# Attention with folded transforms: a shorter forward transform, mixing weights multiplied into wv, and a new order of the small products

**Profiler page.** One profiled execution on the slowest core, in us unless ns is written; L12 is line 12 of the kernel. 1 busy time (PEld: TensorE's weight loads), 2 busy tenths in 40 slices (PEclk: granted clock), 3 DMA queues, 4 the chain that ended last, 5 costly groups with the idle time before them and its releaser, 6 DMA issues.

```text
span 363.6 us, 8196 instructions
## 1 busy us (share of the span) xinstructions
PE 343.1 (94%) x2463; PEld 319.5 (88%) x2464; DVE 252.2 (69%) x657; ACT 217.3 (60%) x438; POOL 169.0 (46%) x216
## 2 busy tenths in 40 slices
PE   7899999999989989999989999999999999999970
PEld 7798778778869689999988999999999999999960
DVE  4565788869799868979966665666656665567850
ACT  1432557456425557999387678667866686655450
POOL 3490611655817327178665424532454235424751
PEclk9999999999999999999999999999999999999996
DMA  8963354443523463173253233312331233112210
GB/s 279 387 202 108 102 188 163 130 131 153 183 86 111 136 194 105 47 206 61 47 119 60 16 58 58 48 16 50 58 53 16 42 44 41 30 17 31 29 14 0
DMA packets 25820, 34.70 MB, mean 95 GB/s; under 512 B 2976, under 2 KB 22336, under 8 KB 25792
## 3 DMA queue, kind: packets, MB, share of 16 engines
q0 software_dynamic: 7664, 12.67, 17.3%
q1 hardware_dynamic: 13776, 17.48, 15.2%
q10 hardware_dynamic: 4352, 4.20, 3.9%
HBM read 22.17 MB, written 12.56 MB: 96 GB/s over the span
## 4 chain that ended last, share of the span: by engine, by line
PE 76%; DMA 6%; DVE 5%; POOL 4%; issue 4%; ACT 1%; SPq 1%; DVEq 0%; ACTq 0%; POOLq 0%
PE banks L1421 8%; PE banks L1402 8%; PE banks L1420 8%; PE banks L1422 8%; PE banks L1403 8%; PE banks L1404 8%; PE banks L1230 8%; PE banks L1205 3%; PE banks L1253 3%; PE banks L1378 2%; PE banks L1399 2%; PE banks L1400 2%; DMA row_shift<-in_L_ffn_b 2%; POOL rows_by_expert L418 1%; DMA ctx_ring<-in_ctx 1%
## 5 line engine op out<-in xcount | busy, mean ns | idle before, releaser
L1420 PE MATMUL banks<-w2hi,hidden_hi 128*128 x280 | 78.9, 282 | 0.5 <-DVE hidden_lo L992 0.3
L1421 PE MATMUL banks<-w2lo,hidden_hi 128*128 x280 | 79.1, 283 | 0.0
L1422 PE MATMUL banks<-w2hi,hidden_lo 128*128 x280 | 79.1, 282 | 0.0
L1402 PE MATMUL banks<-xhat_hi,w1hi 128*128 128x256 f32 x256 | 73.8, 288 | 2.2 <-DVE rank L858 1.3
L992 DVE TENSOR_TENSOR hidden_lo<-hidden,hidden_hi 128x512 fp32r<-128x512 f32 (+1 forms) x76 | 48.6, 653 | 39.0 <-ACT hidden_hi L610 39.0
L1403 PE MATMUL banks<-xhat_lo,w1hi 128*128 128x256 f32 x256 | 72.4, 283 | 0.0
L1404 PE MATMUL banks<-xhat_hi,w1lo 128*128 128x256 f32 x256 | 72.4, 283 | 0.0
L455 POOL TENSOR_TENSOR y_gated<-y_shifted,gates_tile 128x256 f32<-128x256 f32 x35 | 31.9, 911 | 78.6 <-DVE y_shifted L1014 76.5
L464 POOL DMA_INDIRECT out<-y_gated,tokens_tile x35 | 57.4, 1641 | 15.7 <-issue 15.7
L623 ACT ACTIVATE hidden<-banks,b_tile 128x256 f32<-128x256 f32 x128 | 53.3, 467 | 17.1 <-PE banks L1404 16.7
L1420 PEld LDWEIGHTS banks<-w2hi,hidden_hi 128*128 128x128 f32 x280 | 53.2, 190 | 1.0 <-issue 1.0
(11 more groups left out here) (218 smaller groups left out, 646.1 us busy)
## 6 DMA issues: line engine op xcount, KB each, us to landing
rows_in<-rows_by_expert SPq DMA_DIRECT2D x16, 261.0 KB, 3.7
w1raw<-in_L_ffn_w POOLq DMA_DIRECT2D x4, 1024.0 KB, 6.6
w_stage<-in_L_ffn_w ACTq DMA_DIRECT2D x16, 256.0 KB, 3.0
x_ring<-in_x SPq DMA_DIRECT2D x4, 512.0 KB, 5.4
ctx_ring<-in_ctx SPq DMA_DIRECT2D x4, 512.0 KB, 4.7
residual_ring<-in_x SPq DMA_DIRECT2D x4, 512.0 KB, 7.9
out<-residual_ring SPq DMA_DIRECT2D x4, 512.0 KB, 2.6
rows_by_expert<-blank_row SPq DMA_DIRECT2D x6, 261.0 KB, 4.7
```

What stands on the lines that cost most here:

```text
L1402: mm(dst, w1hi[:, r, c, w], xhi[:, r, c, :], start=(c == 0), stop=False)
L1420: mm(dst, hh, whi, start=(h == 0), stop=False)
L1421: mm(dst, hh, wlo, start=False, stop=False)
L1422: last = mm(dst, hl, whi, start=False, stop=(h == HC - 1))
```

**Old kernel.**

| what | value |
|---|---|
| time, median of 3 runs | 365.07 us |
| the profiled execution, its own time | 365.66 us |
| its span in the profile | 363.6 us |
| TensorE (PE) busy | 343.1 us (94%) |
| VectorE (DVE) busy | 252.2 us (69%) |
| ScalarE (ACT) busy | 217.3 us (60%) |
| GpSimd (POOL) busy | 169.0 us (46%) |
| granted TensorE clock, mean | 0.99 |
| PE, DVE busy from 30 to 130 us | 98.4, 82.1 us of 100 |

**Computes.**

```python
# attention, per batch: 16 heads of 16 features
Q, K, V = layernorm(x) @ wq, ctx @ wk, ctx @ wv
corr = irfft(rfft(Q, time) * conj(rfft(K, time)))          # 512 lags
top_vals, top_idx = top_k(corr, 6)
w = softmax(top_vals)
out = sum_i w[i] * V[..., (t - top_idx[i]) % 16]           # roll within the 16 features
x = x + out @ wo
# experts
logits = layernorm(x) @ wr + br
top 2 of 4 experts; gates = softmax
x = x + sum over the chosen e of gate * (gelu(xh @ w1[e] + b1[e]) @ w2[e] + b2[e] - c[e] + sum(c))
c[e] = gelu(b1[e]) @ w2[e] + b2[e]
```

**Change tried.**

- The forward transform is taken about the half step: the second 128 rows of each half are stored mirrored in memory (x gets a mirrored copy for this, wo mirrored rows), and one fold gives four sums. Each of four 128-column tables then takes one matmul, where there were two of 128 columns and two of 256.
- The attention multiplies the mixing matrix into wv first (`mixed_wv`), then that by ctx·wo (`attend`). `ctx_wo` needs nothing of the correlation and is done for batch b+1 in step b; the one of batch 0 stands before its inverse transform.
- K of batch 0 is projected between its two forward transforms.
- Half of the normalization of x for batches 0 and 1 goes to the other engine (VectorE and ScalarE share it); folding batch 1's ctx moves from GpSimd to VectorE; loads of x and ctx for batches 2 and 3 are issued earlier.
- In the last step `unmoved` is spread anew, the load of b2 is issued before the first tiles' loads, and on VectorE the sum x + attention comes ahead of `route` in every step.

```diff
@@ TensorE @@
+SPECTRUM = [(SUM_EVEN, "F_EVEN_RE"), (DIF_EVEN, "F_EVEN_IM"), (DIF_ODD, "F_ODD_RE"), (SUM_ODD, "F_ODD_IM")]
-                        mm(quarters[:, :, 0, :], f[:, 0, w], const("F_AA"), start=True, stop=True)
-                        mm(quarters[:, :, 1, :], f[:, 1, w], const("F_AB"), start=True, stop=True)
-                        for k in range(2):
-                            last = mm(bank[:, 2 * P:4 * P], f[:, 2 + k, w],
-                                      const("F_B")[:, k * D:(k + 1) * D], start=(k == 0), stop=(k == 1))
+                        for k, (part, matrix) in enumerate(SPECTRUM):
+                            last = mm(bank[:, k * P:(k + 1) * P], f[:, part, w], const(matrix), start=True, stop=True)
...
+            def transpose_mix(b):
+                if b + 1 < B:
+                    pe.wait_ge(s_kev, 2 * b + 4)
+                pe.wait_ge(s_mix, b + 1)
+                for k in range(DC):
+                    last = nc.tensor.transpose(ps[:, ATT, k * P:(k + 1) * P], mix[:, k, :], ident)
+                last.then_inc(s_mt, 1)
...
+            def mixed_wv(b):
                 if b + 1 < B:
                     pe.wait_ge(s_prod, 2 * b + 4)
+                pe.wait_ge(s_mtc, b + 1)
+                for d in range(DC):
+                    for c in range(DC):
+                        last = mm(ps[:, ATT + 1, (d * DC + c) * P:(d * DC + c + 1) * P], wv_s[:, c, d * P:(d + 1) * P],
+                                  mixt[:, c, :], start=True, stop=True)
+                last.then_inc(s_wm, 1)
...
+            def attend(b, d):
+                pe.wait_ge(s_wmc, b + 1)
+                pe.wait_ge(s_cwoc, 2 * b + d + 1)
                 for c in range(DC):
+                    last = mm(ps[:, ATT + c, :], wm[:, d, c, :], cwo[:, d, :, :].rearrange("p a n -> p (a n)"),
+                              start=(d == 0), stop=(d == DC - 1))
                 last.then_inc(s_att, 1)
...
-            front(0)
+            front(0, (0,))
             pe.wait_ge(s_wqk, 32)
-            project(0)
+            project(0, (0,))
+            front(0, (1,))
+            project(0, (1,))
             front(1)
...
-            inverse(0, (0,))
-            pe.wait_ge(s_b1t, 1)
-            inverse(0, (1,))
             pe.wait_ge(s_wvo, 32)
+            ctx_wo(0, 0)
+            ctx_wo(0, 1)
+            inverse(0)
...
             for b in range(B):
...
+                elif b + 1 < B:
                     project(b + 1)
+                    transpose_xhat(b - 1)
+                    ctx_wo(b + 1, 0)
+                    logits(b - 1)
+                    transpose_mix(b)
+                    ctx_wo(b + 1, 1, (0,))
+                    mixed_wv(b)
+                    ctx_wo(b + 1, 1, (1,))
                 else:
                     unmoved(0)
+                    transpose_xhat(b - 1)
                     unmoved(1)
+                    logits(b - 1)
+                    transpose_mix(b)
+                    unmoved(2, range(0, 3))
+                    mixed_wv(b)
+                    unmoved(2, range(3, 6))
+                attend(b, 0)
+                attend(b, 1)
                 if b:
                     prefix(b - 1)
...
@@ VectorE @@
+            def fold(dst, a, done, n):
+                v.tensor_tensor(folding[:, 0:2, :], a[:, 0:2, :], a[:, 2:4, :], ALU.add)
+                step(v.tensor_tensor(folding[:, 2:4, :], a[:, 0:2, :], a[:, 2:4, :], ALU.subtract))
+                v.tensor_tensor(dst[:, SUM_EVEN:SUM_ODD + 1, :], folding[:, 0:4:2, :], folding[:, 1:4:2, :], ALU.add)
+                v.tensor_tensor(dst[:, DIF_EVEN:DIF_ODD + 1, :], folding[:, 0:4:2, :], folding[:, 1:4:2, :],
+                                ALU.subtract).then_inc(done, 1)
+                dve.wait_ge(done, n)
...
                     add_att(b)
-                    stats_x1(b)
                     take_in(0, 0, 0, True)
                     split_x(0, 0)
                     row_shift_first()
+                    stats_x1(b)
+                else:
+                    add_att(b)
                 if b:
                     route(b - 1)
                 split_w2(4 * b + 2)
-                if b < B - 1:
-                    add_att(b)
@@ SyncE @@
+            sp.dma_start(kb[:, :, :], b2.partition_broadcast(P)).then_inc(s_b2, 16)
             sp.wait_ge(s_table, 1)
...
-            sp.wait_ge(s_cwo, 2 * B)
-            sp.dma_start(kb[:, :, :], b2.partition_broadcast(P)).then_inc(s_b2, 16)
             x1_out(B - 1)
```

More of the change, by code:

```diff
@@ L43 @@
 _at = 0
-for _name, _n in [("F_AA", P), ("F_AB", P), ("F_B", 2 * D), ("G_RE", D), ("G_IE", D), ("G_RO", D), ("G_IO", D),
+for _name, _n in [("F_EVEN_RE", P), ("F_EVEN_IM", P), ("F_ODD_RE", P), ("F_ODD_IM", P), ("G_RE", D), ("G_IE", D), ("G_RO", D), ("G_IO", D),
                   ("IDENT", P), ("BLOCK", P), ("TRI", P), ("ONES", P), ("IOTA16", DH), ("LAG0", 1), ("NOTDC", 1),
@@ L49, with xattn_ffn_kernel @@
 NCONST = _at
-def xattn_ffn_kernel(nc, x, ctx_in, wq, wk, wv, wo, w1, b1, w2, b2, wr, br, consts, out):
+SUM_EVEN, SUM_ODD, DIF_EVEN, DIF_ODD = range(4)
+SPECTRUM = [(SUM_EVEN, "F_EVEN_RE"), (DIF_EVEN, "F_EVEN_IM"), (DIF_ODD, "F_ODD_RE"), (SUM_ODD, "F_ODD_IM")]
+def xattn_ffn_kernel(nc, x, x_mirrored, ctx_mirrored, wq, wk, wv, wo, w1, b1, w2, b2, wr, br, consts, out):
     with ExitStack() as stack:
@@ L180, in xattn_ffn_kernel, with xhat_t @@
         start_pay = at[0]
+        def xhat_t(b):
+            return xt2 if b == B - 1 else fx[:, :, :].rearrange("p (c i) d -> p c (i d)", c=DC)
         pay = place("rows_ring", [P, 2, NI, ROW])
@@ L216, in log_bank, with k_turn, q_turn @@
             return LOGL if b == B - 1 else LOG
+        def k_turn(b, eo):
+            return 4 * b + (1 + eo if b == 0 else 1 + 2 * eo)
+        def q_turn(b, eo):
+            return 4 * b + (3 + eo if b == 0 else 2 + 2 * eo)
         s_cst, s_wqk, s_wvo, s_wr, s_b1, s_b2, s_w1 = [sem(n) for n in
@@ L230, in xattn_ffn_kernel @@
             ("inverse_ready", "even_copied", "corr_ready", "neg_max_ready", "exp6_ready", "mix_ready")]
-        s_cwo, s_cwoc, s_vwo, s_vwoc, s_mt, s_mtc, s_att, s_x1 = [sem(n) for n in
-            ("ctx_wo_ready", "ctx_wo_copied", "value_wo_ready", "value_wo_copied", "mix_transposed", "mix_t_copied",
+        s_cwo, s_cwoc, s_wm, s_wmc, s_mt, s_mtc, s_att, s_x1 = [sem(n) for n in
+            ("ctx_wo_ready", "ctx_wo_copied", "mixed_wv_ready", "mixed_wv_copied", "mix_transposed", "mix_t_copied",
              "att_ready", "x1_ready")]
@@ L337, in _ @@
                     load_residual(b + 2)
+            sp.wait_ge(s_fc, B)
+            sp.wait_ge(s_inv, 2 * B)
+            sp.wait_ge(s_corr, 2 * B)
+            sp.wait_ge(s_cwo, 2 * B)
+            sp.dma_start(kb[:, :, :], b2.partition_broadcast(P)).then_inc(s_b2, 16)
             sp.wait_ge(s_table, 1)
@@ L380, in rsqrt @@
                     pool.wait_ge(read, b)
+                    if b <= 2 and read is s_xn:
+                        pool.wait_ge(s_half, b)
                 step(nc.gpsimd.tensor_scalar(v[:, :, :], src[:, :, 1:2], EPS, None, ALU.add))
@@ L390, in fold_ctx @@
                 c = cs[:, b % 2, :, :]
[L391 to L394, removed]
+                for op, total, difference in ((ALU.subtract, SUM_ODD, DIF_ODD), (ALU.add, SUM_EVEN, DIF_EVEN)):
+                    step(nc.gpsimd.tensor_tensor(fct[:, :, :], c[:, 0:2, :], c[:, 2:4, :], op))
+                    nc.gpsimd.tensor_tensor(fc[:, total, :], fct[:, 0, :], fct[:, 1, :], ALU.add)
+                    step(nc.gpsimd.tensor_tensor(fc[:, difference, :], fct[:, 0, :], fct[:, 1, :], ALU.subtract))
                 nc.gpsimd.memset(mhalf[:, :, :], -0.5).then_inc(s_fc, 1)
@@ L486, in _, with normed @@
             nc_act = nc.scalar.activation
-            def normed(b, src, dst, r, m, ready, done):
+            def normed(b, src, dst, r, m, ready, done, blocks=range(NI)):
                 act.wait_ge(ready, b + 1)
-                for i in range(NI):
+                for i in blocks:
                     last = nc_act(dst[:, i, 0:D], src[:, i, :], ACT.Identity, bias=m[:, i, :], scale=r[:, i, :])
@@ L494, in norm_x @@
             def norm_x(b):
-                normed(b, xn[:, b % 2, :, :], xn[:, b % 2, :, :], rstd, nmr, s_rstd, s_xn)
+                blocks, done = {0: (range(2, NI), s_half), 1: (range(0, 2), s_xn)}.get(b, (range(NI), s_xn))
+                normed(b, xn[:, b % 2, :, :], xn[:, b % 2, :, :], rstd, nmr, s_rstd, done, blocks)
             def from_bank(use, dst):
@@ L540, in exp_top, with copy_ctx_wo, copy_mixed_wv @@
                 last.then_inc(s_exp6, 1)
[L542 to L554, removed]
+            def copy_ctx_wo(b, c):
+                act.wait_ge(s_cwo, 2 * b + c + 1)
+                if b:
+                    act.wait_ge(s_att, 2 * (b - 1) + c + 1)
+                nc_act(cwo[:, c, :, :], ps[:, INV + c, :], ACT.Copy).then_inc(s_cwoc, 1)
             def copy_mix(b):
                 act.wait_ge(s_mt, b + 1)
```

(125 more changed lines are left out.)

90 lines of the change are left out of this document (47 added, 43 removed).

**Outcome.** The edit cost 0.77% of the run time.

The changed kernel takes 367.78 us (median of 4 runs, 367.58 to 368.4) against 365.11 us: ratio 1.0077, 95% interval 1.0063 to 1.0092. It is 2.7 us slower. Forecast was 356.5 us.

What follows compares the result with a forecast made beforehand. TensorE was taken to bound the changed part. Savings of 6.9 (transform), 3.6 (attention) and 2.8 us (waits) made 13.3; less 3 and 2 us of losses, about 8.5 us remained: 356.5 us, between 353 and 360.

Steps and rivals of the forecast that it cites:

- 10.5 us of matmul work: TensorE's matmul time to be removed: 6.9 us in 16 forward-transform blocks and 3.6 us in four batches of attention.
- 2.8 us of waits: Projecting K first covers 1.7 us waiting for folded x; prefix behind the attention covers 1.1 us waiting for chosen counts.
- 5 us of losses: 3 us for the first expert tile's chain, 2 us for VectorE's longer folds and two ScalarE copies between short products.
- TensorE bounds the part that changes: From 30 to 130 us TensorE is busy 98.4 of 100 us, so matmul time removed comes off the end.
- A block of the transform: One forward-transform column block on TensorE should fall from 1.30 us to 4 times 0.22, saving 0.43 us each.
- Attention: Per batch on TensorE, about 1.8 us three times should become two of those plus 0.9 us, saving 0.9 us.
- The chain behind batch 2's sum: Sum at 105.77, statistics, eight scatters until 124.4, then first expert tile's load; TensorE's savings don't shorten it; 3 us charged.
- an earlier sum: On VectorE, issuing the sum x + attention before routing gives back some 0.8 us on the first tile's chain.
- the earlier load of b2: Removes a 1.3 us wait in the first tile, but statistics now precede the rank it needs; counted as nothing.
- The other side it named: VectorE's fuller steps and the copies stall TensorE another 4 us in three steps, 12 us: about 368.5 us; slower 0.03.

**Why the prediction was wrong.**

**Main cause.** The forecast took 10.5 us of matmul work and 2.8 us of waits off the time, 5 us of losses on, and came to 356.5 us; measured were 367.8. The change took 9.4 us of matmul work from TensorE. At the end of batch 2's attention product the kernel was 4.9 us ahead, and then its last batch lost more than that: from there to the second layer of the first expert tile it took 44.4 us before and 51.0 us after, with TensorE idle 8.6 us instead of 1.4. With the last batch's order put back on TensorE, VectorE and SyncE, and all else changed, the stretch was 47.4 us and the kernel 365.2 us instead of 367.8. So the new order of the last batch accounts for 2.6 us, which is the whole measured loss of 2.7. One piece of it is on VectorE, where the change put a piece of w2 ahead of the table of the first tiles (the diff shown leaves this line out): the piece landed late, and VectorE stood 2.7 us. With the table put first again and nothing else changed, the stretch was 47.8 us; the kernel took 366.4 us in the median, but its runs scatter over 4 us.

**Where the expected gain went beyond that.** A second queue order held more: on ScalarE the copies of ctx·wo, now a step ahead, wait for the attention product, and a piece of w2 stood behind them. VectorE's half of that piece stands ahead of the sum x + attention, so the sum of batch 2 began 2.0 us after the attention's end (0.9 before). The same piece also held up the copies of the next spectra. With it moved ahead of the copies of ctx·wo, on top of the old last order, the kernel took 362.0 us, 3.2 less than without the move and 3.1 less than before the change.

**"TensorE bounds the part that changes."** Its busy share of 98% was true, and with the new loads and folds the statement held up to the end of batch 2's attention: TensorE was busy 5.6 us less there, and 4.9 us came off. It did not hold in the last batch, and not with the new transform in the old kernel: a busy share says that nothing else was last just then, not how far behind the others were. With the new transform alone in the old kernel the time rose to 372.1 us: TensorE waited 2.6 and 3.3 us for folds that had become longer (1.7 and 0.5 us before) and 1.9 us for GpSimd's cross spectrum, and the clock fell after each. With the old transform put into the changed kernel it rose by 3.4 us. The transform was worth 3.4 us with the new loads and folds and less than nothing without them; it was priced from TensorE's side only.

**The sizes.** A block of the transform went from 1.30 to 0.94 us, not to 0.88: 5.8 us instead of 6.9. Attention was right at 0.9 us a batch. The 2.8 us of waits to be saved were not saved: up to batch 2's attention TensorE was idle 5.5 us before and 6.1 after. Two slips of the forecast's arithmetic are small: 1.30 less 0.88 is 0.42 us, 6.7 us in 16 blocks, and 13.3 - 3 - 2 is 8.3, not 8.5.

**The chain behind batch 2's sum, the step that failed.** The forecast named a chain from batch 2's sum over its statistics and eight scatters to the load of the first tile, and charged 3 us because the last batch's ctx·wo products (3.45 us) no longer cover it, with 0.8 us given back by an earlier sum. The rest of the last batch's new order it counted as nothing: the earlier load of b2 against the statistics that now stand ahead of the rank (each token's place among its expert's rows). Measured, idle time of TensorE in this stretch went from 1.4 to 8.6 us. The sum came later relative to the attention (2.0 us behind its end, 0.9 before), not earlier; the load of the first tile's rows started 22.3 us behind it instead of 20.6. What ended last was another chain, without a scatter: a piece of w2 that took 6.6 us to land, VectorE's table behind it, the statistics of the last batch at 130.6 us instead of 127.8, and ScalarE's copies.

**The other side it named**, VectorE and the copies stalling TensorE by 4 us in each of three steps, 368.5 us, lies near the measured 367.8, but by luck: up to the end of batch 2's attention idle time rose by 0.7 us only, and the stalls came in the last batch.

**The load of b2.** With it beside the w2 piece that piece took 6.6 us to land, with it later 4.0 us. Putting it later, with the table first, left the stretch at 47.8 us, since a wait of 1.7 us for the first tile's rows came in place of those that went. So moving it gained nothing; that the load costs nothing isn't shown.

**The clock** was left out of the sum. TensorE's granted clock fell from full to half in stretches worth 1.7 us each or a few in a row. The change had one; with products nobody reads in the waits the trace had none, and the time fell by only 0.5 us (367.3). With the old last order the trace lost 5.2 us of clock in the last batch, and that kernel was still 2.6 us faster than the change. So half clock makes a part of the loss, not most of it.

**Open.** With both queue orders mended the kernel stands at 362.0 us, 5.5 above the forecast, and its trace still loses 6.8 us to half clock and waits 1.5 us for the rows of a tile. What full clock would be worth there wasn't tried. In the kernel with the old last order, extra products left the median where it was (365.6 against 365.2 us), but its trace shows the stretch 1.6 us shorter and the part ahead of it 3 us longer, so that is no answer either. Nor is it settled why in some kernels a w2 piece lands 1.4 us later at 78 us and the milestone, the end of batch 2's attention, comes 3 us late. The new attention, the shared normalization and the earlier loads were never run by themselves, nor was it tried which of the loads and folds the new transform needs.

**What to carry to other kernels.**

When a kernel has one full engine and three that work just ahead of it, price a saving on the full engine against the slack of every chain that feeds it: take the producer's end and the consumer's start from the trace, and ask which moves. In an in-order queue, look at what stands ahead of each instruction of the critical chain and what that waits for: here putting a copy of w2 ahead of two others was worth 3.2 us, and putting a table ahead of a piece of w2 made the stretch 3.2 us shorter, while taking 9.4 us of matmul work out, with a new order of the last batch, gave 2.7 us more instead of less. And where products move ahead of a chain, count how long the engine stands in their place.

**What the runs showed of the hardware that wasn't expected.**

- The granted clock was 1.00 or, for a while, 0.50, hardly between. With the new transform alone it fell 0.7 to 1.3 us after waits of 2.6, 1.9 and 3.3 us had ended. After a wait of 2.8 us at 110 us in the changed kernel it did not fall, and after one of 2.9 us at the same place, with the table put first, it did; in the changed kernel it fell at 142.4 us, with no wait over 0.7 us in the 9 us before. With the old last order it stayed at half for 10 us (113.6 to 123.8 us) with TensorE busy 5.3 of the last 6. The Trainium skill ("TensorE: Matmul & The Clock Gate", Part 1: The HAM clock gate) states that the engine's clock has two levels, 1.2 and 2.4 GHz, and that idleness brings the lower one. The traces agree on the levels; they don't show a rule by which one wait brings it and another doesn't.
- The kernel before the change took 364.49 to 366.45 us over all its runs. Three of the kernels with waits in TensorE scatter more in ten runs each (365.35 to 369.26, 363.81 to 367.07, 362.63 to 367.8 us), but the changed kernel itself (367.58 to 368.4 in four runs) and the one with its waits filled (367.05 to 367.75 in eight) do not. So waits alone don't bring the scatter, and what does isn't shown.
- A fold on GpSimd of the same data in six instructions instead of four took 6.8 us instead of 4.5.
